# Layers phase, third quarter of a turn: the exponential before the three gates on ScalarE, normalising and rotating before the gate products on VectorE

### What does this kernel compute?

```python
def attn_layer(x, Wqkv, qs, ksc, Wo):            # x: 16 x 256 x 128, 16 heads of 64
    q, k, v = split(x @ Wqkv)                     # by head
    q, k = l2norm(q) * qs, l2norm(k) * ksc
    q = q * cos * scale + rotate_half(q) * sin * scale
    k = k * cos * inv + rotate_half(k) * sin * inv
    out = local_attention(q, k, v)                # windows of 32: own and previous window, softmax(8 q.k)
    return out @ Wo

def ffn_layer(x, g, bln, W1, b1, W2, b2):
    xn = layernorm(x) * g + bln
    a, gate = split(xn @ W1 + b1)
    return a * gelu(gate) @ W2 + b2

for i in range(6):
    x = attn_layer(shift_tokens(x), Wqkv[i], ...) + x
    x = ffn_layer(shift_tokens(x), ln_g[i], ...) + x
```

### What was edited?

On ScalarE, the copy of the transposed queries and the exponential of the third group now come ahead of all three gates; before, the copy stood between the second and the third gate and the exponential behind the third. On VectorE, the normalisation of the attention output and the product with the sines now come ahead of the first two gate products; before, they stood behind these two. No step is added or removed, and TensorE's and GpSimd's lists are the same.

```diff
@@ ScalarE, turn, third quarter
                 square(n1, 2)
 
+                q_t_out(gt[2])
+                exps(gs[2])
                 gate(h, 0)
                 gate(h, 1)
-                q_t_out(gt[2])
                 gate(h, 2)
-                exps(gs[2])
                 out_t_out(ga[2])
@@ VectorE, turn, third quarter
                 cosines(n1, 2)
                 row_max(gs[2])
+                norm_out(ga[2])
+                sines(n1, 2)
                 glu(h, 0)
                 glu(h, 1)
-                norm_out(ga[2])
-                sines(n1, 2)
                 glu(h, 2)
```

### What did one profiled run look like?

How to read it: one execution, slowest core, us unless ns; L and a number is a source line. 1 busy time by engine, 2 the same in 40 slices (tenths; PEclk the granted TensorE clock), 3 DMA queues, 4 the chain that set the end, 5 groups by cost and what they waited for, 6 DMA issues and landing times. The chain is left out here.

```text
span 5176.1 us, 120607 instructions
## 1 busy us (share of the span) xinstructions
PE 4712.1 (91%) x45392; PEld 3536.8 (68%) x45392; DVE 3723.4 (72%) x6774; ACT 3166.9 (61%) x5142; POOL 1796.3 (35%) x966
## 2 busy tenths in 40 slices
PE   6888887799999999999999999999999999869999
PEld 2333332577777777777777777777777777648788
DVE  5665664777787787878787777877788777655554
ACT  4666654467666666666666666666666676523333
POOL 0000000555544545445444545445454545200000
PEclk9999998899999999999999999999999999979999
DMA  0000000222222222222222222222222222110000
GB/s 24 7 6 9 9 4 23 70 54 56 55 69 64 56 54 55 72 58 55 55 52 75 55 55 55 71 61 54 56 54 77 54 56 54 40 43 9 8 6 4
DMA packets 133931, 232.27 MB, mean 45 GB/s; under 512 B 29208, under 2 KB 33952, under 8 KB 132128
## 3 DMA queue, kind: packets, MB, share of 16 engines
q1 hardware_dynamic: 133408, 225.16, 16.7%
HBM read 32.11 MB, written 4.19 MB: 7 GB/s over the span
## 5 line engine op out<-in xcount | busy, mean ns | idle before, releaser
L660 POOL TENSOR_TENSOR qk_rotated<-qk_rotated,rotary_sines 128x1024 f32<-128x1024 f32 x384 | 913.9, 2380 | 1434.2 <-DVE rotary_sines L748 1434.2
L671 POOL TENSOR_TENSOR qk_rotated<-qk_rotated,rnorm 128x1024 f32<-128x1024 f32 x384 | 747.4, 1947 | 315.0 <-DVE rnorm L814 307.7
L738 DVE TENSOR_TENSOR qk_rotated<-ps_proj,rotary_scaled 128x1024 f32<-128x1024 f32 x384 | 469.3, 1222 | 354.3 <-ACT qk_squared L502 354.3
L221 PE MATMUL ps_proj<-qkv_w_hi,x_shifted_hi 128*128 128x512 f32 x1152 | 489.8, 425 | 40.2 <-DVE qkv_w_lo L716 24.1
L509 ACT ACTIVATE q_t<-ps_qk_t 128x512 f32<-128x512 f32 x384 | 227.9, 594 | 434.0 <-PE ps_qk_t L277 434.0
L748 DVE TENSOR_TENSOR rotary_sines<-ps_proj,rotary_scaled 128x1024 f32<-128x1024 f32 x384 | 466.5, 1215 | 0.0
L523 ACT ACTIVATE k_t_by_head<-ps_qk_t 64x512 f32<-64x512 f32 x768 | 450.8, 587 | 11.1 <-PE ps_qk_t L286 1.8
L223 PE MATMUL ps_proj<-qkv_w_hi,x_shifted_lo 128*128 128x512 f32 x1152 | 455.8, 396 | 0.0
L222 PE MATMUL ps_proj<-qkv_w_lo,x_shifted_hi 128*128 128x512 f32 x1152 | 453.8, 394 | 0.0
L756 DVE TENSOR_REDUCE qk_sumsq<-qk_squared 128x16 f32<-128x1024 f32 x384 | 452.8, 1179 | 0.1
L502 ACT ACTIVATE qk_squared<-ps_proj 128x1024 f32<-128x1024 f32 x384 | 391.8, 1020 | 70.4 <-DVE qk_sumsq L756 59.1
(11 more groups left out here) (239 smaller groups left out, 10558.3 us busy)
## 6 DMA issues: line engine op xcount, KB each, us to landing
v_by_window<-v_tokens SPq DMA_DIRECT2D x1152, 128.0 KB, 2.4
v_by_window<-v_tokens SPq DMA_DIRECT2D x384, 64.0 KB, 2.1
v_by_window<-v_by_window SPq DMA_DIRECT2D x192, 64.0 KB, 2.0
qkv_w_raw<-in_layer_qk_dram SPq DMA_DIRECT2D x7, 1664.0 KB, 7.7
layer_w<-in_layer_w_dram SPq DMA_DIRECT2D x6, 580.5 KB, 3.9
layer_w<-in_layer_w_dram SPq DMA_DIRECT2D x6, 512.0 KB, 3.6
f_x<-in_x_dram SPq DMA_DIRECT2D x8, 256.0 KB, 2.8
f_x_tail<-in_x_dram SPq DMA_DIRECT2D x8, 256.0 KB, 3.3
```

Source lines behind the costliest of these rows:

```text
L221: mm(out, hi, HI[:, o:o + 512], start=True, stop=False)
L660: tt(u, u, TB[:], ALU.add).then_inc(added, 1)
L671: tt(u, u, r.unsqueeze(3).broadcast_to((P, 2, 8, DH)), ALU.mult).then_inc(scaled, 1)
L738: tt(U[m.p][:, t, x, :].rearrange("p (h e) -> p h e", e=DH), PJ[b][:].rearrange("p (h e) -> p h e", e=DH), cos, ALU.mult).then_inc(rot, 1)
```

### How long did it take before?

| | |
|---|---|
| time, median of 3 runs | 5169.5 us (5169.47 to 5174.12) |
| profiled execution: its own time | 5177.87 us |
| profiled execution: span | 5176.1 us |
| TensorE (PE) busy | 4712.1 us, 91% |
| VectorE (DVE) busy | 3723.4 us, 72% |
| ScalarE (ACT) busy | 3166.9 us, 61% |
| GpSimd (POOL) busy | 1796.3 us, 35% |
| granted TensorE clock, mean | 0.98 of full speed |

### What happened to the run time?

Change in run time: +4.1%.

The changed kernel took 5379.3 us (median; 5378.38 to 5390.74) against 5169.5 us before: a ratio of 1.0409, 95% interval 1.0391 to 1.0427, so 210 us slower. The profiled execution has a span of 5377.8 us.

A forecast was written before the change was run, and what follows sets the result against it. The prediction took TensorE, busy 91% of the span, to bound the layers phase. About 1.65 us and 0.55 us made 2.2 us a turn, over 96 turns 211 us, so about 5375 us, range 5300 to 5440.

The forecast's parts named there:

- The chain ahead of the key projection: Third quarter, shift matmul to key projection: exponential, table load, two gates, gate product put the projection about 1.65 us later.
- The late fourth exponential: Table load back to Exp delays VectorE's row sum by up to 1.28 us; 0.55 us a turn reaches TensorE.
- The case for not slower: Late engines catch up in TensorE's stall, its row-maximum waits shrink equally: about 5160 us; chances 0.03 faster, 0.03 within 0.2%.

### Why the prediction had the time right, with one term too large and one missing

The main cause of the 210 us is that the gates now stand behind the third exponential and its change of function table on ScalarE, and TensorE's key projection has to wait for them, since it overwrites the bank that the gate products read. TensorE waits there 2.04 us a turn (144.9 us in 71 turns) where it did not wait before.

- **The chain ahead of the key projection: right, a little too short.** The prediction added the rest of the shift matmul, exponential, load, two gates and one product, and put the projection about 1.65 us later. It came 1.77 us later (4.00 us after the shift matmul in place of 2.23). The missing tenth is in the hand-offs, reckoned as 0.1 us in all: from the start of the shift matmul, itself shown as 0.48 us long, to the start of the exponential alone it took 0.65 us.
- **What of it is the table load.** With the gates replaced by a function that needs no table, the new order took 5223.1 us and the old one 5173.3 us: the order alone is worth 50 us, and the other 160 us hang on the loads. In the median third quarter, from the third shift matmul to the fourth, the order alone adds 0.48 us (9.44 to 9.92) and the load 1.30 us (9.92 to 11.22). The old order hid both loads: the load back to Exp delayed the third exponential by 1.41 us, and TensorE asked for its result still later. "ScalarE: Activation LUTs" in the Trainium skill, section "What ACT_TABLE_LOAD costs", gives 1283 ns for the load, and the trace agrees (1283 ns); it adds a drain of about 1380 ns for a total of about 2.66 us a switch, but here the first gate starts 1.31 us after the end of the exponential (2480.36 to 2481.67), so on this chain only the load counts, and the measurement decides.
- **Which engine's order.** With only ScalarE's list changed the kernel took 5674.9 us (one run), with only VectorE's 5204.5 us. VectorE's move by itself costs 30 us, but given ScalarE's move it saves 296 us (5674.9 - 5379.3): without it the normalisation and two transposes behind it wait for the late gates too, 3.67 us a turn, and every third quarter has a lower granted clock. The two effects do not add.
- **The late fourth exponential: path right, term about three times too large.** The load back to Exp now stands ahead of the fourth exponential. The prediction took VectorE's row sum behind it to be up to 1.28 us late, took off 0.54 us of idle time, and let 0.55 us a turn reach TensorE by way of VectorE's sum of squares and the next square. The row sum was 1.36 us late (2.82 us after the fourth shift matmul in place of 1.46), but in an ordinary turn 0.10 us reached the second shift matmul of the next turn (9.18 to 9.28 us after the first). The next row maximum was only 0.38 us late (1.53 us behind the start of the scores in place of 1.15): beside the 0.54 us of idle time, VectorE's first step behind the sum of squares took 0.23 us in place of 0.59, for a reason that is not shown. The normalisation behind it had 0.18 us more of idle time, in which VectorE waited for TensorE's values product. In the turn of each layer in which VectorE splits weights it had no idle time, and 0.87 us reached TensorE (10.63 to 11.50); without table loads it was 10.63 again. In the mean turn the term is 0.11 us (9.202 to 9.308) and the greater part of the 0.08 us from the fourth shift matmul to the first: under 0.2 us in place of 0.55.
- **The half clock: missing from the prediction.** In 11 of the 71 third quarters from 1200 to 4000 us the granted clock averages 0.87: TensorE idles about 2 us and then runs the key projection and the feed-forward product at 1.2 GHz, the lower of its two levels. That makes the quarter about 1.7 us longer (12.9 us in place of 11.2) and costs 1.7 x 11 / 71 = 0.26 us in the mean turn. With the idle stretch filled by repeated transposes, no third quarter had a lower clock, the mean quarter fell by the same 0.26 us (11.50 to 11.24), and the time fell from 5379.3 to 5361.1 us. "TensorE: Matmul & The Clock Gate" in the Trainium skill, section "HAM oscillation — how this bites in real kernels", tells of a kernel in which waits for DMA between bursts of matmuls make the next burst start throttled; here waits for VectorE did the same in 11 of 71 turns.
- **The case for not slower** was that TensorE's waits for row maxima, which it had before as well, would shrink by as much as it stalled. They did not: 176.7 us in 75 turns before and 172.3 us in 71 after, 2.36 and 2.43 us a turn. This is what the prediction held, that these waits follow TensorE's own earlier steps. It took the wait in the second quarter for about as long as the 0.71 us in the third; in the trace before it was 0.97 us.

So the sum of 2.2 us a turn was met by 2.24 partly by chance: 0.48 us for the order, 1.30 for the load, 0.26 for the half clock, 0.11 and 0.08 in the two stretches behind the late exponential, and 0.02 for five turns with a later chain, less 0.01 from the second shift matmul to the third. A term that was some 0.36 us too large made up for a chain 0.13 us longer than reckoned and a clock that the sum did not hold. The last addition has a slip, too: 5169.5 us and 211 us make 5381 us, where the prediction put 5375. Open is the second turn of each layer with a longer stretch (10.70 to 13.11 us before, 11.74 to 12.26 us after), which holds the rest of the 0.08 us.

### What carries over to other kernels?

A table load that costs nothing in one place of an engine's list can cost its whole length in another: look for the engine that waits for the first result behind it, and keep the switch where its engine idles anyway, or ahead of a result that is not needed soon. Before moving a step ahead of another, follow what each of the two releases; here the step moved back released a bank that the busiest engine needed, the step moved ahead nothing urgent. A delay of a helper engine is worth what is left of it after the idle time on its way and after the work that the main engine has before it asks for the result: of 1.36 us, 0.10 us reached TensorE in an ordinary turn, and 0.87 us where VectorE had no idle time.

### What did the runs show of the hardware?

An idle stretch of about 2 us in TensorE's otherwise dense work was enough, in 11 of 71 turns, to let the work behind it run at half clock: six matmuls of 512 columns 0.43 us apart in place of 0.23. One of these stretches:

```profile
2522.16 0.63 PE L221 MATMUL ps_proj<-qkv_w_hi,x_shifted_hi 128*128 128x512 f32 x1 [2.06 <-DVE gate L855]
2522.58 0.63 PE L222 MATMUL ps_proj<-qkv_w_lo,x_shifted_hi 128*128 128x512 f32 x1
2523.01 0.63 PE L223 MATMUL ps_proj<-qkv_w_hi,x_shifted_lo 128*128 128x512 f32 x1
```

With only ScalarE's list changed, and 3.67 us of waiting, the granted clock was lower in 65 of 65 third quarters, and with only VectorE's changed, and 0.53 us, in none (longest third quarter 9.75 us). In the changed kernel the idle time in front of the projection's first matmul was 2.06 us in five turns, four of them at half clock, and 1.78 us in the other 66, seven of them at half clock; what sets the 11 apart is not shown. Useless matmuls in the gap bought back about 18 us.
